# A whole transformer layer on eight cores: the 8-bit weights' rounding by two accumulating DMAs and two grids, with z's products, attention's end and grid work at other places

## The chip, the cores and the metric

The kernel runs on the eight NeuronCores of one Trainium2 chip, each with one sequence of the batch. Every core has the same program and its own copy of the weights; the cores exchange nothing. The metric is the device time of the slowest core in microseconds (us). Engines are named as in the profile: PE (TensorE), DVE (VectorE), ACT (ScalarE), POOL (GpSimd), SP (the queue that starts plain DMAs). Each works through its own list of instructions in order and waits on semaphores.

## The reference

For x of 8 sequences, 256 tokens, 256 features in float32:

```python
x = x + attn_a(ln(x))      # LN, multi-query attention (16 heads of 16, one k and v, causal), LN, MLP 256-1024-256 with gelu
x = x + ffn(ln(x))         # silu(h @ q8(gate) * s1) * (h @ q8(up) * s2), then @ q8(down) * s3; inner size 768
x = x + attn_b(ln(x))      # one head of 256, not causal, biases on q, k, v and the output
x = x + ffn(ln(x))         # the same ffn again
def q8(w): return w.astype(float8_e4m3fn).astype(w.dtype)     # rounding of the weights to 8-bit floats
```

## The kernel before

One sequence is two halves of 128 tokens (HALVES). Every matrix is split into a high and a low part in the type fp32r, and a product takes three passes (high by high, high by low, low by high). `ORDER` (line 54) is one list of steps by hand, `name.index`; every engine walks the same list and does its own share of each step, so the list fixes the order on all engines. `BANK` gives each step its PSUM banks, `WARM` filler matmuls with zeros. `ACT_PREP`, `DVE_PREP` and `POOL_PREP` say behind which step an engine does which piece of weight preparation; such a piece stands in the engine's list like any other instruction.

The steps around the change: `sm`, `mt`, `st`, `pv`, `ta`, `nrm` are the first attention (products, maxima, exponentials, values, transposes, normalisation), `ts`, `wo` its output projection, `bn2`, `var2`, `ln2`, `tr2` the second layer norm (DVE statistics, POOL's power for rstd at line 480, DVE `hn`, transposes on PE with the affine behind them), `fc`, `proj` the gelu MLP, `gu`, `down` the first 8-bit MLP, `tr4`, `vw`, `g`, `cq`, `sb`, `pt`, `out` the second attention, `gv`, `dv` the last MLP. In `proj` the products of chunk c wait for `wproj_lo` of that chunk (DVE, line 717) and for `mid_lo` of the gelu output (DVE, line 897, tile qst). `tw`, `mqk`, `wvo` join weight matrices of the second attention ahead of time; the third part of `wvo` holds bias products with one column each: shift and z.

The rounding of a weight matrix (gate, up, down, each in two chunks of 128 x 768) goes in stages. `m`: DVE masks the exponents of the weights into a bfloat16 tile, the grid (line 726). `g`: DVE turns it into minus 1.5 x 2^20 x the power of two, from a least value on (line 731). `s`: DVE subtracts this from the weight, in float32 and in place, which rounds it (line 735). `b`: POOL starts an accumulating DMA that adds the grid back (line 467). `c`, or the conversions on ACT (lines 535 and 538): two multiplications that treat the largest values as the 8-bit type does. Gate and down share one grid tile (`GRID_OF`), so down's `m` waits for gate's last accumulating DMA of the same chunk (`GRID_BEFORE`).

## Time and profile before

| | |
|---|---|
| time, median of 3 runs | 95.67 us (95.31 to 97.05) |
| profiled execution | 94.61 us |
| its span on the slowest core | 92.9 us (cores 90.8 to 92.9) |
| busy: PE, DVE, ACT, POOL | 89%, 77%, 65%, 38% |

The page shows the slowest core, core 5. The clock row is the TensorE clock granted, in tenths of full speed, over 40 equal slices of 2.32 us. DMA is the mean busy share of 16 engines. In the chain of waits each piece is what the end had to wait for. The MB and KB of a transfer are those of the larger side.

### The profile page before, as it was taken

How to read it: one execution, taken by the hardware profiler on the slowest of the kernel's cores; microseconds unless marked ns; L12 is line 12 of the kernel's file. 1: busy time of each engine (PE TensorE's matmuls, PEld its weight loads, DVE VectorE, ACT ScalarE, POOL GpSimd, SP SyncE). 2: the span in 40 equal slices, each digit the busy share in tenths (PEclk: the TensorE clock that was granted, in tenths of full speed). 3: DMA queues.
4: the chain of work that ended last, by engine and by line, in shares of the span. 5: the costliest groups of instructions: out<-in, count | busy, mean ns of one | idle time of the engine just before them, and what ended most of it. 6: DMA issues, size and time to landing. Idle time of an engine off the chain costs nothing.

```text
span 92.9 us, 1686 instructions; the slowest of 8 cores (90.8 to 92.9 us)
## 1 busy us (share of the span) xinstructions
PE 82.7 (89%) x549; PEld 65.1 (70%) x549; DVE 71.2 (77%) x175; ACT 60.2 (65%) x125; POOL 35.2 (38%) x57
## 2 busy tenths in 40 slices
PE   5967998998899998799999699999699989999960
PEld 1313886754433696599999299999599865699950
DVE  5689868997999887889999838968614879548860
ACT  5407579999968729989999868860324283368500
POOL 6579305978495737030504663104009004000000
PEclk9999999999999999999999999999958999999999
DMA  0799999999999999306000193000000000000002
GB/s 21 148 205 249 254 219 297 276 319 323 241 259 348 316 253 230 91 8 169 0 0 0 37 235 77 0 0 0 0 7 0 0 0 0 0 4 0 7 24 89
DMA packets 6681, 10.93 MB, mean 118 GB/s; under 512 B 784, under 2 KB 4112, under 8 KB 6672
## 3 DMA queue, kind: packets, MB, share of 16 engines
q1 hardware_dynamic: 5120, 7.15, 27.2%
q0 software_dynamic: 1552, 3.67, 18.0%
q8 instruction: 5, 0.08, 0.3%
q14 instruction: 4, 0.03, 0.1%
HBM read 6.88 MB, written 0.26 MB: 77 GB/s over the span
## 4 chain that ended last, share of the span: by engine, by line
PE 52%; DVE 20%; ACT 17%; DMA 4%; issue 3%; POOL 1%
PE bank L965 38%; PE bank L1021 4%; DMA x_in<-in_x 4%; PE bank L1043 3%; ACT wfc_raw L658 3%; ACT probs L625 2%; DVE grid L726 2%; ACT mid_hi L662 2%; DVE gate_raw L735 2%; ACT qst L613 2%; DVE bnst L768 2%; PE bank L1105 2%; DVE grid L731 1%; PE bank L1117 1%; DVE wproj_lo L717 1%
## 5 line engine op out<-in xcount | busy, mean ns | idle before, releaser
L1021 PE MATMUL bank<-zeros_b 128*128 128x512 bf16 x31 | 10.1, 472 | 1.8 <-DVE zeros_b L741 1.0
L480 POOL TENSOR_TENSOR rstd<-mv,neg_half 128x1 f32<-128x1 f32 x8 | 5.0, 628 | 15.9 <-DVE mv L772 15.7
L864 DVE TENSOR_REDUCE m<-bank 128x2 f32<-128x512 f32 (+1 forms) x12 | 7.5, 685 | 1.8 <-PE bank L1108 1.7
L911 DVE SCALAR_TENSOR_TENSOR wfc_raw<-bank,columns,wproj_raw 128x256 f32<-128x256 f32 x12 | 5.8, 483 | 3.7 <-ACT wproj_raw L672 3.1
L672 ACT ACTIVATE wproj_raw<-bank,columns 128x256 f32<-128x256 f32 x12 | 5.7, 476 | 3.1 <-PE bank L965 3.0
L625 ACT ACTIVATE probs<-bank 128x512 f32<-128x512 f32 x12 | 6.6, 597 | 1.1 <-PE bank L1137 0.8
L1021 PEld LDWEIGHTS bank<-zeros_b 128*128 128x128 bf16 x31 | 3.2, 112 | 5.7 <-issue 2.2
L595 ACT ACTIVATE in_hi<-bank 128x256 fp32r<-128x256 f32 x6 | 2.2, 383 | 6.6 <-PE bank L1043 6.6
L965 PE MATMUL bank<-down_8bit,mid_hi 128*128 128x256 f32 x24 | 5.8, 289 | 0.0
L1134 PE MATMUL bank<-qst,kst 128*128 128x512 f32 x12 | 5.0, 466 | 0.8 <-DVE qst L844 0.4
L965 PE MATMUL bank<-down_8bit,qst 128*128 128x256 f32 x24 | 5.5, 287 | 0.0
L521 POOL TENSOR_SCALAR_AFFINE_SELECT probs<-probs 128x512 f32<-128x512 f32 x6 | 4.6, 796 | 2.2 <-ACT probs L625 2.2
L965 PE MATMUL bank<-in_hi,gate_8bit 128*128 128x256 f32 x24 | 5.0, 287 | 0.6 <-ACT in_hi L595 0.6
L680 ACT ACTIVATE mid_hi<-wfc_raw 128x256 fp32r<-128x256 f32 x12 | 5.0, 413 | 0.7 <-DVE wfc_raw L911 0.6
L916 DVE TENSOR_TENSOR qst<-wfc_raw,mid_hi 128x256 fp32r<-128x256 f32 x12 | 5.0, 417 | 0.3 <-ACT mid_hi L680 0.3
L666 ACT ACT_TABLE_LOAD x4 | 5.1, 1283 | 0.1
L965 PE MATMUL bank<-in_lo,gate_8bit 128*128 128x256 f32 x24 | 4.9, 284 | 0.0
L965 PE MATMUL bank<-in_lo,up_8bit 128*128 128x256 f32 x24 | 4.8, 281 | 0.0
L965 PE MATMUL bank<-in_hi,up_8bit 128*128 128x256 f32 x24 | 4.8, 280 | 0.0
L965 PEld LDWEIGHTS bank<-down_8bit,mid_hi 128*128 128x128 f32 x24 | 4.4, 188 | 0.3 <-ACT mid_hi L680 0.3
L965 PE MATMUL bank<-in_hi,wfc_hi 128*128 128x256 f32 x16 | 4.0, 286 | 0.6 <-DVE in_hi L803 0.6
L965 PEld LDWEIGHTS bank<-in_hi,gate_8bit 128*128 128x128 f32 x24 | 3.7, 189 | 1.2 <-issue 1.2
(234 smaller groups left out, 271.7 us busy)
## 6 DMA issues: line engine op xcount, KB each, us to landing
wfc_raw<-in_wfc SPq DMA_DIRECT2D x1, 1024.0 KB, 9.8
wproj_raw<-in_wproj SPq DMA_DIRECT2D x1, 1024.0 KB, 18.1
wfc_lo<-wfc_raw POOLq DMA_DIRECT2D x2, 512.0 KB, 10.7
gate_raw<-in_gate_w SPq DMA_DIRECT2D x1, 768.0 KB, 13.8
up_raw<-in_up_w SPq DMA_DIRECT2D x1, 768.0 KB, 15.1
down_raw<-in_down_w SPq DMA_DIRECT2D x1, 768.0 KB, 19.1
gate_raw<-grid POOLq DMA_DIRECT2D x2, 384.0 KB, 6.6
up_raw<-grid_up POOLq DMA_DIRECT2D x2, 384.0 KB, 6.3
```

Source lines behind the costliest of these rows:

```text
L480: pool.tensor_tensor(rstd[:, i, c:c + 1], v, neg_half[:, :], ALU.pow).then_inc(rstd_ok[i], 1)
L521: pool.affine_select(out=blocks(probs[i][:, r, :], 4), in_=blocks(probs[i][:, r, :], 4), compare_op=ALU.is_ge, fill=0.0, base=0, pattern=[ ...
L625: act.activation(probs[i][:, r, :], bank(step, i, r)[:, :], ACT.Exp, scale=HD ** -0.5)\
L666: act.activation(scratch[:, :], ident[:, 0:1], NEXT_TABLE[key])
L672: act.activation(silu[:, S * t:S * t + S], bank(step, i, 2 * t)[:, 0:S], ACT.Silu, scale=col["gate_scale"][:, t:t + 1]).then_inc(silu_ok, 1)
L680: act.activation(mid_hi[:, t - 1, :], full[:, S * t - S:S * t], ACT.Copy).then_inc(fuse_hi, 1)
L864: dve.reduce_max(dst, src, axis=AX_X).then_inc(max_ok[i], 1)
L911: dve.scalar_tensor_tensor(out=full[:, f], in0=bank(step, i, 2 * t + 1)[:, 0:S], scalar=col["up_scale"][:, t:t + 1], in1=silu[:, f], op0=A ...
L916: dve.tensor_tensor(mid_lo[:, t - 1, :], full[:, S * t - S:S * t], mid_hi[:, t - 1, :].bitcast(F32), ALU.subtract).then_inc(fuse_lo, 1)
L965: ins = pe.matmul(o, sta, mov, start=(first and n == 0), stop=(last and n == len(products) - 1))
L1021: pe.matmul(bank(step, i)[:, :], zeros_b[:, :], zeros_b[:, :].unsqueeze(1).broadcast_to([P, 4, P]), start=True, stop=True)
L1134: ins = pe.matmul(b[:, :], keys, qst[:, 4 * g:4 * g + 4, tokens(min(i, 1))], start=True, stop=not masked)
```

## The change

The stage `s` is no longer a subtraction of tensors: DVE makes a second grid, the rounder, with the positive sign, in memory that is free by then (`rounder_chunk`: y and x_in for gate, probs0 for up and down). `b` is now an accumulating DMA that adds this rounder to the weight, and a new stage `r`, a second accumulating DMA, adds the negative grid when the first has landed. The pieces stand at other places in the lists: all of up's DVE work behind `raw.0`, down's behind `tr2.1` and in `fc`, and all `r` transfers in POOL's list behind `fc.0`. Down's `m` still waits for gate's last transfer, which is now `r`.

Beside this: `wvo` is cut in other pieces and placed otherwise; the shift products get a step of their own behind `ln4.1`, and z's products go to `z.0` and `z.1` beside `tr3`, are read out by ACT in `gu` and split by DVE behind `down`. In `tr2` ACT and DVE take one of two feature blocks each, for both halves. The load of the gelu table moves from `raw.1` to behind `ts.1`, one wfc chunk and one wproj chunk of ACT's to later places. Fillers stand ahead of `tr4.0`, behind it and behind `tr4.1` instead of only behind `tr4.1`. In `down` three early products of the second half are taken ahead instead of two.

```diff
-    st.2.01 pv.0 st.2.23 raw.0 pv.1 pv.2 ta.0 raw.1 ta.1 nrm.0 nrm.1 wvo.0.0 ts.0 ts.1
-    wo.0 bn2.0 wo.1 tw.0 var2.0 bn2.1 var2.1 ln2.0 ln2.1 sum.0 wvo.0.1 tr2.0 tr2.1 sum.1
-    fc.0 proj.0 mqk.0 bn3.0 var3.0 bn3.1 var3.1 ln3.0 ln3.1 tr3.0 tr3.1
-    gu.0 down.0 sc3.0 res3.0 bn4.0 sc3.1 res3.1 var4.0 bn4.1 var4.1 ln4.0 ln4.1 wvo.0.2 tr4.0 tr4.1 warm.9 vw.0
+    st.2.01 pv.0 st.2.23 raw.0 pv.1 pv.2 ta.0 raw.1 ta.1 nrm.0 nrm.1 ts.0 wvo.0.0 ts.1
+    wo.0 bn2.0 wo.1 tw.0 wvo.0.1 var2.0 bn2.1 var2.1 ln2.0 ln2.1 sum.0 tr2.0 tr2.1 wvo.0.2 sum.1
+    fc.0 proj.0 mqk.0 bn3.0 var3.0 bn3.1 var3.1 ln3.0 ln3.1 tr3.0 z.0 tr3.1 z.1
+    gu.0 down.0 sc3.0 res3.0 bn4.0 sc3.1 res3.1 var4.0 bn4.1 var4.1 ln4.0 ln4.1 shift.0 warm.8 tr4.0 warm.9 tr4.1 warm.10 vw.0
...
-WARM = {0: (0, 10), 1: (2, 4), 9: (7, 2),
+WARM = {0: (0, 10), 1: (2, 4), 8: (7, 2), 9: (5, 2), 10: (0, 1),
...
-        ("wo", 0): 3, ("wo", 1): 4, ("tr2", 0): 7, ("tr2", 1): (5, 2), ("fc", 0): (0, 1, 2, 7), ("proj", 0): (4, 3),
-        ("tw", 0): (0, 1), ("mqk", 0): 6, ("wvo", 0): (6, 6, 1), ("tr3", 0): 7, ("tr3", 1): 5, ("gu", 0): FFN_BANKS, ("down", 0): (4, 6),
+        ("wo", 0): 3, ("wo", 1): 4, ("tr2", 0): (7, 3), ("tr2", 1): (5, 2), ("fc", 0): (0, 1, 2, 7), ("proj", 0): (4, 3),
+        ("tw", 0): (0, 1), ("mqk", 0): 6, ("wvo", 0): (6, 6, 6), ("shift", 0): 1, ("tr3", 0): 7, ("tr3", 1): 5, ("gu", 0): FFN_BANKS, ("down", 0): (4, 6),
...
-ACT_PREP = {"start": ["wkv0"], "tr1.1": ["wq0"], "selq.0.2": ["wo0"], "sm.1": ["wfc0", "wfc1", "wfc2"],
-            "st.2": ["wfc3"], "tw.0": ["wproj0", "wproj1"], "tr2.1": ["wproj2", "wproj3"],
+ACT_PREP = {"start": ["wkv0"], "tr1.1": ["wq0"], "selq.0.2": ["wo0"], "sm.1": ["wfc0", "wfc1"],
+            "st.2.1": ["wfc2"], "st.2": ["wfc3"], "tw.0": ["wproj0"], "tr2.1": ["wproj1", "wproj2", "wproj3"],
             "fc.0": ["gate0", "gate1", "up0"]}
 
-DVE_PREP = {"var1.1": ["wkv"], "tr1.1": ["wq"], "sm.2": ["gate.m0", "gate.g0"],
-            "mt.2": ["gate.s0", "gate.m1", "gate.g1"], "raw.0": ["gate.s1", "up.m0", "up.g0", "up.s0"],
-            "tr2.1": ["up.m1", "up.g1", "up.s1", "wproj.l0"], "fc.0.0": ["wproj.l1"], "fc.0.1": ["wproj.l2"],
-            "fc.0.2": ["wproj.l3", "down.m0"], "fc.0.3": ["down.g0"], "fc.0": ["down.m1", "down.g1"],
-            "var3.0": ["down.s0"], "ln3.1": ["down.s1"]}
+DVE_PREP = {"var1.1": ["wkv"], "tr1.1": ["wq"], "sm.2": ["gate.m0", "gate.s0"],
+            "mt.2": ["gate.g0", "gate.m1", "gate.s1", "gate.g1"],
+            "raw.0": ["up.m0", "up.s0", "up.g0", "up.m1", "up.s1", "up.g1"],
+            "tr2.1": ["down.m0", "down.s0", "down.g0", "wproj.l0"], "fc.0.0": ["down.m1", "down.s1"],
+            "fc.0.1": ["wproj.l1"], "fc.0.2": ["wproj.l2"], "fc.0.3": ["wproj.l3", "down.g1"]}
 
 SHIFTED_LO = {"wo": 1, "wfc": 2}
 GRID_OF = {"gate": 0, "up": 1, "down": 0}
 GRID_BEFORE = {"down": "gate"}
-POOL_PREP = {"vp.0": ["wo0", "wfc0"], "st.1": ["gate.b0"], "raw.1": ["gate.b1", "wfc1", "up.b0"],
-             "fc.0": ["up.b1", "up.c1"], "var3.1": ["down.b0"], "tr3.1": ["down.b1", "down.c0", "down.c1"]}
+POOL_PREP = {"vp.0": ["wo0", "wfc0"], "st.1": ["gate.b0", "gate.b1"], "raw.1": ["up.b0", "wfc1", "up.b1"],
+             "fc.0": ["gate.r0", "gate.r1", "up.r0", "down.b0", "up.r1", "down.b1", "down.r0", "down.r1", "up.c1"],
+             "tr3.1": ["down.c0", "down.c1"]}
...
-        NEXT_TABLE = {("raw", 1): ACT.Gelu_apprx_tanh, ("proj", 0): ACT.Silu, ("down", 0): ACT.Exp, ("out", 0): ACT.Silu}
+        NEXT_TABLE = {("ts", 1): ACT.Gelu_apprx_tanh, ("proj", 0): ACT.Silu, ("down", 0): ACT.Exp, ("out", 0): ACT.Silu}
...
+        def rounder_chunk(name, n):
+
+            if name == "gate":
+                return flat((y, x_in)[n]).bitcast(BF16)[:, 0:KT * FF // 2]
+            at = KT * FF // 2 * (n + 2 * (name == "down"))
+            return flat(probs[0]).bitcast(BF16)[:, at:at + KT * FF // 2]
...
-                    pool.wait_ge(summed8[name], n + 1)
+                    if stage == "b":
+
+                        pool.wait_ge(rounder8[name], n + 1)
+                        pool.dma_start(chunk(raw[name], n), rounder_chunk(name, n), accum_op=ALU.add)\
+                            .then_inc(shifted8[name][n], 16)
+                        return
+                    pool.wait_ge(shifted8[name][n], 16)
+                    pool.wait_ge(grid8[name], n + 1)
                     pool.dma_start(chunk(raw[name], n), grid_chunk(name, n), accum_op=ALU.add)\
                         .then_inc(rounded8[name][n], 16)
...
-                    for k in range(KT)[i:]:
-                        act.wait_ge(*done(key, k * i))
-                        ins = act.activation(in_full[:, k, tokens(i)], norm_tile(step, i, k), ACT.Identity,
-                                             scale=col["ln2_g"][:, k:k + 1], bias=col["ln2_b"][:, k:k + 1])
-                    ins.then_inc(affine[i], 1)
-                    if i == 1:
-                        act.wait_ge(affine[0], 2)
-                        act.activation(in_hi[:, :, tokens(0)], in_full[:, :, tokens(0)], ACT.Copy)\
-                            .then_inc(affine_hi[0], 1)
+                    act.wait_ge(*done(key, i))
+                    act.activation(in_full[:, i, tokens(i)], norm_tile(step, i, i), ACT.Identity,
+                                   scale=col["ln2_g"][:, i:i + 1], bias=col["ln2_b"][:, i:i + 1]).then_inc(affine[i], 1)
...
+                            act.wait_ge(z_made, KT)
+                            act.activation(shift[:, KT + 1:2 * KT + 1], bank("proj", 0, 0)[:, H:H + KT], ACT.Copy)\
+                                .then_inc(z_raw_ok, 1)
...
-                    dve.wait_ge(grid8[name], n + 1)
-                    dve.tensor_tensor(whole, whole, g, ALU.subtract).then_inc(summed8[name], 1)
+                    dve.wait_ge(base2_begun, HALVES)
+                    dve.wait_ge(binade8[name], n + 1)
+                    dve.tensor_scalar(rounder_chunk(name, n), g, LEAST_BINADE, -MINUS_ROUNDER, ALU.max, ALU.mult)\
+                        .then_inc(rounder8[name], 1)
...
-                elif key == ("tr2", 1):
-
-                    dve.wait_ge(*done(key))
-                    dve.tensor_scalar(in_full[:, 0, tokens(i)], norm_tile(step, i, 0), col["ln2_g"][:, 0:1],
-                                      col["ln2_b"][:, 0:1], ALU.mult, ALU.add).then_inc(affine[i], 1)
-                    dve.wait_ge(affine[i], 4)
+                elif step == "tr2":
+
+                    c = 1 - i
+                    dve.wait_ge(*done(key, c))
+                    dve.tensor_scalar(in_full[:, c, tokens(i)], norm_tile(step, i, c), col["ln2_g"][:, c:c + 1],
+                                      col["ln2_b"][:, c:c + 1], ALU.mult, ALU.add).then_inc(affine[i], 1)
+                    dve.wait_ge(affine[i], 3 + i)
                     dve.tensor_copy(in_hi[:, :, tokens(i)], in_full[:, :, tokens(i)]).then_inc(affine_hi[i], 1)
-                    for j in range(HALVES):
+                    for j in range(HALVES) if i == 1 else ():
                         dve.wait_ge(*split_hi(step, j))
...
-                if key == ("tr4", 1):
-
-                    dve.wait_ge(shift_ok, 1)
+                if key == ("down", 0):
+
...
 
 
+                    r, c = parts[0], max(0, parts[0] - 1)
                     pe.wait_ge(loaded["wvb"], 16)
                     pe.wait_ge(loaded["wout"], 16)
-                    for r in parts:
-                        if r != 1:
-                            emptied(step, i, r)
-                        if r < KT:
-                            ins = accumulate([(bank(step, i)[:, H * r:H * r + H], raw["wvb"][:, k, P * r:P * r + P],
-                                               raw["wout"][:, k, :]) for k in range(KT)])
-                        else:
-                            o, b = bank(step, i, r), col["bqkvb"]
-                            accumulate([(o[:, 0:H], b[:, 2 * KT + k:2 * KT + k + 1].broadcast_to([P, P]),
-                                         raw["wout"][:, k, :]) for k in range(KT)])
-                            for t in range(KT):
-                                c = slice(P * t, P * t + P)
-                                accumulate([(o[:, H + t:H + t + 1], wqk[:, KT + k, c], b[:, k:k + 1])
-                                            for k in range(KT)])
-                                accumulate([(o[:, H + KT + 1 + t:H + KT + 2 + t], wqk[:, k, c],
-                                             b[:, KT + k:KT + k + 1]) for k in range(KT)])
-                            ins = accumulate([(o[:, H + KT:H + KT + 1], b[:, k:k + 1].broadcast_to([P, P]),
-                                               b[:, KT + k:KT + k + 1]) for k in range(KT)])
-                        ins.then_inc(pe_done[0], 1)
+                    if r == 0:
+                        emptied(step, i, 0)
+                    ins = accumulate([(bank(step, i)[:, H * c:H * c + H], raw["wvb"][:, k, P * c:P * c + P],
+                                       raw["wout"][:, k, :]) for k in ((0,), (1,), range(KT))[r]],
+                                     first=(r != 1), last=(r != 0))
+                    ins.then_inc(pe_done[0], 1)
+                if step == "shift":
+                    emptied(step, i)
+                    o, b = bank(step, i), col["bqkvb"]
+                    accumulate([(o[:, 0:H], b[:, 2 * KT + k:2 * KT + k + 1].broadcast_to([P, P]), raw["wout"][:, k, :])
+                                for k in range(KT)])
+                    for t in range(KT):
+                        accumulate([(o[:, H + t:H + t + 1], wqk[:, KT + k, P * t:P * t + P], b[:, k:k + 1])
+                                    for k in range(KT)])
+                    ins = accumulate([(o[:, H + KT:H + KT + 1], b[:, k:k + 1].broadcast_to([P, P]),
+                                       b[:, KT + k:KT + k + 1]) for k in range(KT)])
+                    ins.then_inc(pe_done[0], 1)
+                if step == "z":
+                    accumulate([(bank("proj", 0, 0)[:, H + i:H + i + 1], wqk[:, k, P * i:P * i + P],
+                                 col["bqkvb"][:, KT + k:KT + k + 1]) for k in range(KT)]).then_inc(z_made, 1)
...
+                    pe.wait_ge(z_raw_ok, 1)
                     for j in range(HALVES):
                         emptied(step, i, j)
                     for j in range(HALVES):
                         for t in range(MT_FF + 1):
-                            if t < MT_FF and (j == 0 or t > 1):
+                            if t < MT_FF and (j == 0 or t > 2):
                                 product(j, t, mid_hi, fuse_hi)
                             if t > 0:
                                 ins = product(j, t - 1, mid_lo, fuse_lo)
-                            if j == 0 and t in (4, 5):
-                                product(1, t - 4, mid_hi, fuse_hi)
+                            for early in {4: (0, 1), 5: (2,)}.get(t, ()) if j == 0 else ():
+                                product(1, early, mid_hi, fuse_hi)
```

## Rows read from the trace of the kernel before

**Rows 1.** The page: span, busy share, clock and DMA in 40 slices.
```profile
span 92.9 us, 1686 instructions; the slowest of 8 cores (90.8 to 92.9 us)
...
PE 82.7 (89%) x549; PEld 65.1 (70%) x549; DVE 71.2 (77%) x175; ACT 60.2 (65%) x125; POOL 35.2 (38%) x57
...
PEclk9999999999999999999999999999958999999999
DMA  0799999999999999306000193000000000000002
```

**Rows 2.** Spans and mean granted clock of single cores.
```profile
core 0: 90.8 us, clock 1.000
...
core 5: 92.9 us, clock 0.982
```

**Rows 3.** Chain of waits, core 5: start, length, engine, tile, line.
```profile
53.37 12.20 PE bank L965 x96
65.57 0.29 PE bank L1043 x2
...
79.47 0.22 PE bank L1043 x2
```

**Rows 4.** The same chain on core 0.
```profile
65.06 0.29 PE bank L1043 x2
...
77.36 0.22 PE bank L1043 x2
```

**Rows 5.** Stretch of core 5: length, busy PE, PEld, DVE, ACT, POOL, clock, DMA.
```profile
66.80:70.40 3.60, 3.60 (x16) 3.36 (x17) 0.92 (x4) 0.72 (x3) 0.58 (x1) 0.53 0.02 5
```

**Rows 6.** DVE in order of time, core 5: start, length, engine, line, operation.
```profile
25.38 0.99 DVE L726 TENSOR_SCALAR grid<-gate_raw 128x768 int16<-128x768 int16 x1
...
27.71 0.95 DVE L735 TENSOR_TENSOR gate_raw<-gate_raw,grid 128x768 f32<-128x768 f32 x1
...
29.16 0.36 DVE L731 TENSOR_SCALAR grid_up<-grid_up 128x768 bf16<-128x768 bf16 x1
...
38.75 0.55 DVE L726 TENSOR_SCALAR grid_up<-up_raw 128x768 int16<-128x768 int16 x1
...
42.14 0.69 DVE L717 TENSOR_TENSOR wproj_lo<-wproj_raw,wproj_hi 128x512 fp32r<-128x512 f32 x1
...
51.77 0.54 DVE L781 TENSOR_SCALAR hn<-bank,mv,rstd 128x256 f32<-128x256 f32 x1 [0.25 <-POOL rstd L480]
...
65.08 0.41 DVE L781 TENSOR_SCALAR hn<-att_raw,mv,rstd 128x256 f32<-128x256 f32 x1 [0.16 <-POOL rstd L480]
```

**Rows 7.** POOL in order of time, core 5.
```profile
30.81 1.15 POOL L467 DMA_DIRECT2D up_raw<-grid_up  x1
...
41.00 0.90 POOL L467 DMA_DIRECT2D up_raw<-grid_up  x1 [4.40 <-DVE up_raw L735]
44.53 1.25 POOL L463 TENSOR_SCALAR up_8bit<-up_raw 128x768 fp32r<-128x768 f32 x1 [2.64 <-DMA up_raw<-grid_up]
...
51.19 0.55 POOL L480 TENSOR_TENSOR rstd<-mv,neg_half 128x1 f32<-128x1 f32 x1 [0.24 <-DVE mv L772]
```

**Rows 8.** Landings of up_raw, core 5, then 4; POOL's queue, 35.6 to 38.
```profile
DMA to landing us min/median/max: 3.4/9.2/15.1
...
DMA to landing us min/median/max: 3.4/7.3/12.7
...
q0 software_dynamic: 228, 0.53, 100.4%
```

**Rows 9.** PE in order of time, core 5 (PEld: a weight load).
```profile
43.93 0.19 PEld L965 LDWEIGHTS bank<-wproj_hi,mid_hi 128*128 128x128 f32 x1
...
49.75 1.89 PE L965 MATMUL bank<-wqk 128*128 128x256 f32 x8
...
63.28 1.84 PE L965 MATMUL bank<-columns,wqk 128*128 128x1 f32 x16
...
66.78 0.89 PE L1021 MATMUL bank<-zeros_b 128*128 128x512 bf16 x2 [0.72 <-DVE in_lo L823]
```

More of the change, by code:

```diff
@@ L218, in norm_tile @@
         def norm_tile(step, i, k):
-            return bank(step, 1, k)[:, 0:P] if i == 1 else bank(step, 0)[:, P * k:P * k + P]
+            return bank(step, i, k)[:, 0:P] if parts_of(step, i) == KT else bank(step, i)[:, P * k:P * k + P]
         loaded = {n: sem(f"loaded_{n}") for n in list(shapes) + list(shapes8) + ["columns", "rows"]}
@@ L229, in build @@
         grid8 = {n: sem(f"grid8_{n}") for n in shapes8}
-        summed8 = {n: sem(f"summed8_{n}") for n in shapes8}
+        rounder8 = {n: sem(f"rounder8_{n}") for n in shapes8}
+        shifted8 = {n: [sem(f"shifted8_{n}_{c}") for c in range(2)] for n in shapes8}
         rounded8 = {n: [sem(f"rounded8_{n}_{c}") for c in range(2)] for n in shapes8}
@@ L295, in build @@
         shift_ok, z_hi_ok, z_ok, cq_ok, mbc_ok = sem("shift_ok"), sem("z_hi_ok"), sem("z_ok"), halves("cq_ok"), halves("mbc_ok")
-        bvo_ok, bout_ok = sem("bvo_ok"), sem("bout_ok")
+        bvo_ok, bout_ok, z_made, z_raw_ok = sem("bvo_ok"), sem("bout_ok"), sem("z_made"), sem("z_raw_ok")
         sel_ok, kst_ok, qst_first, qst_ok = sem("sel_ok"), sem("kst_ok"), sem("qst_first"), sem("qst_ok")
@@ L329, in last_read @@
             if step == "wvo":
-                return (wvo_ok, wvo_ok, bvo_ok)[r], 1
+                return wvo_ok, 1
+            if step == "shift":
+                return bvo_ok, 1
             if step == "tw":
@@ L343, in last_read @@
             if step in AFFINE:
-                return affine[i], int(step[2]) * (i + 1)
+                return affine[i], i + 1 if step == "tr1" else 3 + i
             if step in SPLITS:
@@ L636, in _ @@
                 if key == ("tr2", 1):
-                    act.wait_ge(*done(("wvo", 0), 1))
+                    act.wait_ge(*done(("wvo", 0), 2))
                     act.activation(flat(wvo_hi), bank("wvo", 0)[:, :], ACT.Copy).then_inc(wvo_hi_ok, 1)
                 if key == ("tr4", 1):
-                    act.wait_ge(*done(("wvo", 0), 2))
-                    act.activation(shift[:, :], bank("wvo", 0, 2)[:, H:H + 2 * KT + 1], ACT.Copy).then_inc(shift_ok, 1)
+                    act.wait_ge(*done(("shift", 0)))
+                    act.activation(shift[:, 0:KT + 1], bank("shift", 0)[:, H:H + KT + 1], ACT.Copy).then_inc(shift_ok, 1)
                 if key == ("vw", 0):
-                    act.activation(bvo, bank("wvo", 0, 2)[:, 0:H], ACT.Copy).then_inc(bvo_ok, 1)
+                    act.activation(bvo, bank("shift", 0)[:, 0:H], ACT.Copy).then_inc(bvo_ok, 1)
                 if key == ("raw", 1):
@@ L881, in _ @@
                         .then_inc(cur_ok[1][i], 1)
-                if key == ("tr4", 1):
-                    dve.wait_ge(shift_ok, 1)
+                if key == ("down", 0):
+                    dve.wait_ge(z_raw_ok, 1)
                     z = shift[:, KT + 1:2 * KT + 1]
@@ new lines, in _ @@
+                    if r == 0:
[4 more added lines that the diff above has]
+                    ins.then_inc(pe_done[0], 1)
+                if step == "shift":
+                    emptied(step, i)
[8 more added lines that the diff above has]
+                    ins.then_inc(pe_done[0], 1)
```

## The prediction, made before the changed kernel was run

> **What bounds the kernel now.** I read the page first [rows 1]. TensorE (PE) is busy 89% of the span, so outside the phases between layers every microsecond is set by its order of products, and what can be gained lies where it waits or runs slowly. Two things stand out: the granted clock falls in slices 33 and 34 of a core that otherwise runs at full clock, and the DMA engines are busy without a break until about 38 us and then nearly idle. The means by core [rows 2] say that the clock row is not common to all: core 0 held its clock and ended 2.1 us before core 5. The chain of waits of core 5 [rows 3] beside that of core 0 [rows 4] shows where: at the transposes after the first 8-bit MLP (65.57 and 65.06) core 0 is 0.51 us ahead, at the transposes before the last MLP (79.47 and 77.36) it is 2.11 ahead. The stretch of 3.6 us after 66.8 has the clock at 0.53 [rows 5]. So the fall costs 2.11 - 0.51 = 1.6 us. Then I read VectorE (DVE) [rows 6], GpSimd (POOL) [rows 7], the transfers [rows 8], and PE where it enters the projection and attention's end [rows 9].
>
> **The rounding, in DVE time.** Each of six weight chunks now has three DVE operations: mask (0.55), grid (0.36), and an f32 subtraction of grid from weight (0.95) [rows 6]. The subtraction goes; a second grid-like operation (0.36) takes its place: 0.59 us less for each, 3.5 us in all. Not all of it is on the path. The short operations double while POOL works on SBUF (the mask at 25.38 took 0.99), so between 24.5 and 27.1, where POOL clears probabilities, four short ones replace a subtraction, a mask and a grid and end at about the same time. Behind it, six short ones (2.5) replace the late gate subtraction, mask, grid and subtraction (2.7): attention's normalisation comes 0.2 us earlier. The affine of the second layer norm loses one of the three ACT pieces and one ACT copy, but DVE gets them ahead of its own, and the larger part of wvo's products and the sums now stand between the last transpose and the first fc product; I take 0 to 0.2 gain for this block, and count 0, since the next item waits for a transfer and swallows it.
>
> **The rounding, in transfers.** Instead of one accumulating transfer a chunk there are two, six more of 384 KB on POOL's queue. A transfer is served behind those issued before it: the transfer of the first up chunk, issued at 30.81, landed 9.2 us later, at 40.0, though one issued at 41.00 into an idle queue landed after 3.4 [rows 7, 8]. In the saturated stretch the queue moved 0.53 MB in 2.4 us [rows 8], that is 1.75 us for a chunk of 0.39 MB. Up to 40.0 the queue has the same bytes before and after (wo, wfc, two gate chunks, one up chunk), only in another order. New behind them are: up.b1, which lands at 41.75, gate.r0 at 43.5, gate.r1 at 45.25, up.r0 47.0, down.b0 48.75, up.r1 50.5, down.b1 52.25. On core 4 the same up transfer landed 1.9 us sooner after its issue [rows 8], so all of these may be 1.9 earlier: on both cores the queue's bytes are nearly through when that landing comes, and what it waits for is a straggling engine. The Trainium skill ("DMA: Bandwidth & Descriptors", Latency and other measured facts) says that two of the sixteen engines are usually slower under GpSimd's transfers; by that the lag stays, and the later times are the right ones.
>
> **Who waits for that.** DVE's list after the second layer norm now begins with down's mask, which overwrites the gate grid and so waits until gate.r0 has landed. DVE comes there at 38.75 [rows 6] and stands until 43.5 (core 4's pace: 41.6). Behind that instruction in its queue are wproj_lo of chunk 0, every gelu_lo and all other wproj_lo. After the wait come three short operations (1.25), wproj.l0 (0.6, from one 0.69 long that overlaps the next) at 45.3, gelu_lo (0.6), two short ones (0.87), gelu_lo, wproj.l1 at 47.9; then l2 at 49.1 and l3 at 50.3. PE loads weights for the first product that needs l0 at 43.93 [rows 9]; now l0 is there in time. It stands 1.4 us, does 8 passes of 0.12 (0.95; all 96 from 53.37 on take at most 12.20/96 = 0.127 [rows 3]), stands until 47.9, and waits a little again for l3; eight products of the first half and 14 of the second follow, and the projection ends at 52.95 instead of 49.75, where the next products start [rows 9]: hn's second half by this way ends at 54.8, against 51.77 + 0.54 = 52.31 [rows 6].
>
> POOL is later still. Its list holds down.r0, down.r1 and the up conversion ahead of both rstd of the third layer norm. down.r1 can be issued when down.b1 has landed (52.25), takes 0.90, the conversion 1.25, two rstd 0.55 each, hn 0.5 [rows 6, 7]: 56.0, that is 3.7 later than now. With core 4's landings it is 54.1, 1.8 later. I take the middle, **+2.8 us**, since both sorts of core are in the program and the one that now ends last has the late landings. The 0.2 from attention is lost in this wait. z's first two products (4 passes for each, 0.115 a pass: 1.84 for 16 [rows 9]) lie in the wait of PE for hn and for in_hi: nothing. If hn came in time, the first four would delay the second transposes by up to 0.45.
>
> **The end of the first 8-bit MLP and attention's start.** One more early product in down fills a gap of 0.12; DVE is the bound there, so 0. PE's work between down and the transposes loses 8 one-column passes (0.9). Now it is still in them when hn's second half is ready at 65.08 + 0.41 = 65.49 [rows 6]; the warm-up fills stand behind in_lo at 66.78 and take 0.44 at full clock [rows 9], so that vw begins at 67.2. After: the two transposes start at about 65.0 and 65.65, with fills ahead and between, in_hi's second half is done at 66.4 and vw starts at 66.55: **-0.65 us**. z's read-out and split cost ACT 0.2 in a pipeline with gaps, and DVE 0.35 in its wait for down: 0. If that cover is missing, 0.2 to 0.5.
>
> **The clock.** In the 4 us before the fall PE had four wide passes and four transposes, and between them 20 one-column passes, 16 of them 1.84 us long [rows 9]. After, half of the z and shift passes are gone and four or five 512-column fills stand there instead. I count the fall as avoided: **-1.6 us**, bounds -1.6 and 0; core 0 held its clock even before, so the stretch is near the edge and a little more work should be enough.
>
> **The sum** on core 5: 92.9 + 2.8 - 0.65 - 1.6 = 93.45, that is +0.55. The profiled execution took 94.61, the median of the runs shown is 95.67, 1.06 above it; I put the difference on the median: **96.2 us** (in the profiled execution 95.2).
>
> **Rivals.**
> *The clock falls in the new place.* In the 4.05 us from 43.9 PE would have 0.95 us of products: no more wide work than before the fall at 66.8. At half the clock a pass takes 0.24 instead of 0.12; 18 passes to l3 cost some 2 more, of which the wait for POOL hides 0.5 to 1.2, and the tail of the projection adds another 0.3 to 1.5. Or the fall at 66.8 stays (+1.6). Both give +1.0 to +2.4 over the forecast: 97.2 to 98.6. For it: core 5 fell after a stretch in which PE was never without some instruction for long. Against: with core 4's landings the gaps are 1.35 and 0.4 only. [...] Chance 0.30.
> *The new transfers are hidden (faster).* If gate.r0 lands by about 40.5, DVE's slack against PE covers the rest and POOL reaches rstd in time; then the sum is 92.9 - 0.3 - 0.65 - 1.6 = 90.35, on the median 93.1 (92.3 to 94.2). It needs a queue that serves chunks in under 0.5 us each, or a laggard that catches up and idle engines that run faster than the 1.75. For it: 1.9 us of spread between cores, and DMA engines that are free after 38. Against: the transfer into the idle queue still took 3.4. Chance 0.27.
> *POOL's issues are held up.* The added DVE operations are of the short kind that collides with POOL [rows 6]. If each delays an issue by 0.4, only the last two are not behind the queue: +0.8, 97.0. The issues at 30.81 and 41.00 took 1.15 and 0.90, so a delay of this size has been seen once. The Trainium skill ("SBUF — State Buffer", SBUF: two separate sides) says that GpSimd cannot write descriptors while such an operation runs. Chance 0.03.
>
> **Chances.** The forecast has 0.40, its own range 95.0 to 97.6. Two per cent, about what a measurement here can tell from no change, is 93.8 to 97.6. Faster: 0.24 of the hidden case. Slower: 0.26 of the clock case and 0.04 of the forecast's edge. Same: the rest, 0.46. The range that leaves 0.2 out is 92.9 to 98.3.
>
> **What would show it.** DVE's mask of down (line 726 before) idle for 3 to 5 us on a transfer into gate_raw; PE idle before products with wproj_lo; POOL's rstd of the third norm behind the up conversion, at 52 or later; the first gate product near 56 instead of 53.4; a clock row without the gap near 67; vw 0.65 earlier after down's end. The prediction is wrong if gate.r0 lands before 40.5, or if the clock row has a new gap near 46.

## The result, and the profile after

| | kernel before | changed kernel |
|---|---|---|
| median of the runs taken side by side | 96.28 us (95.31 to 97.05, 4 runs) | 98.75 us (97.72 to 99.4, 4 runs) |
| ratio | | 1.032, 95% interval 1.021 to 1.043 |
| profiled execution, its slowest core | 94.61, 92.9 us | 97.72, 95.9 us |

The ratio compares only fast executions, without those in which one half of the chip's cores ran at a lower clock or the time was over 1.5% above the best, so it is not the quotient of the two medians. The changed kernel is slower by 3%. The prediction was 96.2 us against 95.67, and its range ended at 98.3. The page of the changed kernel shows core 2, beside [rows 1]:

```profile
span 95.9 us, 1710 instructions; the slowest of 8 cores (90.9 to 95.9 us)
PE 83.9 (88%) x552; PEld 66.2 (69%) x552; DVE 67.5 (70%) x177; ACT 59.5 (62%) x124; POOL 39.1 (41%) x63
PEclk9999999999999999999655999999999999999999
```

VectorE (DVE) has 3.7 us less to do (71.2 before). The fall of the clock near 67 us is gone, and there is a new one in slices 20 to 22, which are 45.6 to 52.7 us: the stretch in which the projection runs. DVE's list around it, beside [rows 6]:

```profile
37.20 0.76 DVE L824 TENSOR_TENSOR in_lo<-in_full,in_hi 128x256 fp32r<-128x256 f32 x2
43.95 0.56 DVE L741 TENSOR_SCALAR grid<-down_raw 128x768 int16<-128x768 int16 x1 [6.00 <-DMA gate_raw<-grid]
44.62 0.36 DVE L751 TENSOR_SCALAR probs<-grid 128x768 bf16<-128x768 bf16 x1
44.90 0.35 DVE L746 TENSOR_SCALAR grid<-grid 128x768 bf16<-128x768 bf16 x1
45.17 0.69 DVE L732 TENSOR_TENSOR wproj_lo<-wproj_raw,wproj_hi 128x512 fp32r<-128x512 f32 x1
...
47.91 0.68 DVE L732 TENSOR_TENSOR wproj_lo<-wproj_raw,wproj_hi 128x512 fp32r<-128x512 f32 x1
```

DVE stands 6.0 us in front of down's mask, and the first two pieces of `wproj_lo` come at 45.17 and 47.91; before, the first came at 42.14. TensorE (PE) on the same core, in order of time, stands twice on them:

```profile
45.91 0.38 PE L983 MATMUL bank<-wproj_hi,mid_hi 128*128 128x256 f32 x1 [2.46 <-DVE wproj_lo L732]
48.64 0.58 PE L983 MATMUL bank<-wproj_hi,mid_hi 128*128 128x256 f32 x1 [0.91 <-DVE wproj_lo L732]
```

The two stretches, columns as in [rows 5]:

```profile
43.20:48.50 5.30, 2.07 (x11) 1.57 (x9) 4.33 (x9) 5.21 (x9) 2.59 (x3) 0.78 0.50 120
48.50:55.00 6.50, 6.36 (x37) 6.36 (x38) 4.00 (x9) 2.87 (x4) 2.87 (x5) 0.65 0.92 223
```

PE works 2.07 of 5.3 us, with the mean granted clock at 0.78 of 2.4 GHz, and in the 6.5 us behind it the clock is 0.65 on the mean, so it was at 1.2 GHz for most of them. GpSimd (POOL), to set beside [rows 7]:

```profile
46.12 0.92 POOL L485 DMA_DIRECT2D up_raw<-grid_up  x1
...
52.43 0.86 POOL L485 DMA_DIRECT2D down_raw<-grid  x1 [2.60 <-DMA down_raw<-probs]
53.36 0.84 POOL L474 TENSOR_SCALAR up_8bit<-up_raw 128x768 fp32r<-128x768 f32 x1
54.73 0.56 POOL L498 TENSOR_TENSOR rstd<-mv,neg_half 128x1 f32<-128x1 f32 x1 [0.53 <-DVE mv L789]
```

Here POOL waits 0.53 us for DVE's statistics of PE's result, so PE is the later of the two; on core 0, where the clock stayed up, the rstd at 54.02 follows the up conversion without a pause, so POOL is the later.

**The eight cores can be compared with each other.** The span and the mean clock, for three of them:

```profile
core 0: 93.9 us, clock 1.000
core 1: 90.9 us, clock 1.000
core 2: 95.9 us, clock 0.964
```

The mask of down starts, by DVE's list of each core, at 43.70 on core 0, 40.58 on core 1, 43.95 on core 2, 42.65 on core 3 (span 92.9, clock 1.000). On the three at full clock the span is the mask's start plus 50.20, 50.32 and 50.25: a transfer that lands 3.1 us later ends the core 3.0 later. On core 2 it is plus 51.95, 1.7 us more than core 0, whose mask is as late. Cores 4, 5 and 7, each at 0.982, have 51.5, 51.6 and 51.7; core 6, at 0.998, has 50.6.

How long PE stands does not decide alone whether the clock falls. By PE's list of each core, it stood 1.66 + 1.52 us at the two pieces on core 0, 1.10 + 1.53 on core 3 and 1.73 + 1.72 on core 6, and these kept their clock through the projection; cores 2, 5 and 7 lost it after 2.46 + 0.91, 1.43 + 1.71 and 1.46 + 1.72, and core 4 after a single 1.52. The first stretch on core 4, then on core 6:

```profile
43.20:48.50 5.30, 3.31 (x20) 3.10 (x20) 5.19 (x10) 5.21 (x9) 3.33 (x4) 0.84 0.85 201
```

```profile
43.20:48.50 5.30, 2.18 (x17) 1.78 (x15) 4.34 (x9) 5.17 (x10) 2.56 (x3) 1.00 0.43 102
```

### The profile page after: what moved, and what is told of

Same layout as the page of the kernel before. It is cut to its first block, busy times and chain, and to the rows that moved or that the text cites. A ratio compares the mean times of both kernels' runs of the same rounds, so it can differ in the third digit from the quotient of the medians.

```text
span 95.9 us, 1710 instructions; the slowest of 8 cores (90.9 to 95.9 us)
## 1 busy us (share of the span) xinstructions
PE 83.9 (88%) x552; PEld 66.2 (69%) x552; DVE 67.5 (70%) x177; ACT 59.5 (62%) x124; POOL 39.1 (41%) x63
## 4 chain that ended last, share of the span: by engine, by line
PE 61%; DMA 12%; DVE 10%; ACT 9%; issue 4%; POOL 1%; DVEq 0%; POOLq 0%
PE bank L983 42%; DMA gate_raw<-grid 8%; PE bank L1039 4%; DMA x_in<-in_x 3%; PE bank L1061 3%; PE bank L1170 3%; ACT probs L637 2%; PE bank L1152 2%; ACT qst L625 2%; PE bank L1123 1%; PE bank L1135 1%; DVE qst L915 1%; POOL rstd L498 1%; DVE grid L741 1%; PE bank L1126 1%
## 5 line engine op out<-in xcount | busy, mean ns | idle before, releaser
L1039 PE MATMUL bank<-zeros_b 128*128 128x512 bf16 x34 | 10.7, 452 | 1.0 <-DVE zeros_b L758 1.0
L498 POOL TENSOR_TENSOR rstd<-mv,neg_half 128x1 f32<-128x1 f32 x8 | 4.4, 553 | 17.4 <-DVE mv L789 17.2
L983 PE MATMUL bank<-wproj_hi,mid_hi 128*128 128x256 f32 x16 | 6.0, 382 | 3.4 <-DVE wproj_lo L732 3.4
L983 PEld LDWEIGHTS bank<-wproj_hi,mid_hi 128*128 128x128 f32 x16 | 4.4, 274 | 3.9 <-DVE wproj_lo L732 3.9
L983 PE MATMUL bank<-wproj_lo,mid_hi 128*128 128x256 f32 x16 | 5.7, 364 | 0.0
L741 DVE TENSOR_SCALAR grid<-down_raw 128x768 int16<-128x768 int16 x2 | 1.1, 555 | 6.0 <-DMA gate_raw<-grid 6.0
L539 POOL TENSOR_SCALAR_AFFINE_SELECT probs<-probs 128x512 f32<-128x512 f32 x6 | 4.0, 698 | 2.2 <-ACT probs L637 2.2
## 6 DMA issues: line engine op xcount, KB each, us to landing
down_raw<-in_down_w SPq DMA_DIRECT2D x1, 768.0 KB, 25.4
```

The lines of the kernel that those rows point to most:

```text
L498: pool.tensor_tensor(rstd[:, i, c:c + 1], v, neg_half[:, :], ALU.pow).then_inc(rstd_ok[i], 1)
L539: pool.affine_select(out=blocks(probs[i][:, r, :], 4), in_=blocks(probs[i][:, r, :], 4), compare_op=ALU.is_ge, fill=0.0, base=0, pattern=[ ...
L983: ins = pe.matmul(o, sta, mov, start=(first and n == 0), stop=(last and n == len(products) - 1))
L1039: pe.matmul(bank(step, i)[:, :], zeros_b[:, :], zeros_b[:, :].unsqueeze(1).broadcast_to([P, 4, P]), start=True, stop=True)
```

## Experiments: the two halves of the change

**The moves alone.** The rounding stages, the places of the weight pieces in DVE's and POOL's lists and their semaphores are those of before; wvo, shift, z, tr2 and the fillers are as changed. Of the edit, the stage `s`:

```diff
...
-    dve.tensor_scalar(rounder_chunk(name, n), g, LEAST_BINADE, -MINUS_ROUNDER, ALU.max, ALU.mult)
+    dve.tensor_tensor(whole, whole, g, ALU.subtract).then_inc(summed8[name], 1)
...
```

What was written ahead of it, for this and for the opposite, the kernel before with only the new rounding:

> The changed kernel with the rounding as before (float32 subtraction on DVE, one accumulating transfer a chunk, the places in DVE's and POOL's lists as before); wvo, shift and z products, second norm's affine, gelu table, fillers and early products as changed. Theory (the loss is all in the rounding's transfers): 1.5 to 2.5 us below before, clock 1.0 at 63 to 71 us on all cores, vw about 0.5 us sooner behind down. Rival (the new places of z, wvo or the affine cost something): equal to before or slower, with PE later at the first fc product or at the third norm's second transposes.

> The kernel before with only the rounding changed (two accumulating transfers, two grids, their places in DVE's and POOL's lists). Theory: carries the whole loss, the mask of down waits 3 to 6 us for a transfer, and the clock can fall both in the projection and near 70: 3.5 to 6 us above before, 0.5 to 2.5 above the changed kernel. Rival (the loss comes from the combination with the new PE order): less than 2 us above before.

The moves alone: 93.09 us, ratio 0.9755 (0.968 to 0.983), and again in a later comparison:

> The kernel with the old rounding and all the other moves again, beside the changed kernel with VectorE's list set late, on the same chip. If the new rounding is worth what it takes off VectorE once it is placed where nothing waits for it, this kernel is 0.2 to 0.6 us slower than that one; if the added transfers cost more than VectorE's 3.5 us of work bring, it is 0.3 to 0.8 us faster, as the separate runs suggest (0.9755 against 0.9802, their intervals overlap).

93.19 us, 0.9751 (0.972 to 0.978). (The kernel beside which it was to be set, with VectorE's list alone set late, came out at 1.068, see below, so this is only a repeat.) The rounding alone: 99.75 us, 1.046 (1.037 to 1.055), in the range that was expected. So the change is two changes of opposite sign. Added up they make +2.1%, at the lower end of the 2.1 to 4.3% measured for both together. The clock row of the moves alone:

```profile
PEclk9999999999999999999999999999999999999998
```

All eight cores end between 90.0 and 90.4; before, they lay between 90.8 and 92.9.

## Experiments: what the mask waits for

**A tile of its own.** Down's grid in a part of probs2, so that its mask overwrites nothing that gate still needs.

```diff
-GRID_OF = {"gate": 0, "up": 1, "down": 0}
-GRID_BEFORE = {"down": "gate"}
+GRID_OF = {"gate": 0, "up": 1, "down": 2}
+GRID_BEFORE = {}
...
-        grids = [grid, sb("grid_up", [P, KT * FF], BF16)]
+        grids = [grid, sb("grid_up", [P, KT * FF], BF16),
+                 probs[2][:, :, :].rearrange("p a n -> p (a n)").bitcast(BF16)[:, 0:KT * FF]]
```

> The changed kernel, but down's grid has memory of its own (the probabilities of the last attention unit, free by then), so that its mask no longer waits for gate's last transfer. Theory (the wait): DVE's mask of down starts at 37 to 38 us without idle time, wproj_lo of chunk 0 is there before PE wants it at 43, PE is not starved in the projection and its clock stays at 1.0 there. POOL's list is unchanged, so the third norm's rstd still stands behind down.r1, which waits for a transfer that lands at 49 to 52, and starts at 51 to 54; PE then idles ahead of the first 8-bit MLP instead of in the projection. Time: 1 to 3 us less than the changed kernel, that is 0 to 1.5 us above before. Rival (the twelve transfers themselves slow the engines and loads, whoever waits): PE stays starved or the projection is as late as in the changed kernel, time within 0.7 us of it.

98.06 us, ratio 1.027 (1.021 to 1.034), against 1.032 (1.021 to 1.043) for the changed kernel: the 1 to 3 us expected did not come, and no gain can be told from noise. The mask of core 4 of this kernel:

```profile
45.36 0.56 DVE L742 TENSOR_SCALAR probs<-down_raw 128x768 int16<-128x768 int16 x1 [4.24 <-DMA down_raw<-in_down_w]
```

It now waits for the load of down's weights itself, on all eight cores (masks between 38.75 and 45.36, 41.47 on the mean; 42.91 in the changed kernel). So behind the wait for the shared tile stood a second one. In the changed kernel the load is issued at 18.11 on core 2 and lands 25.4 us later, at 43.5, while gate.r0 lands at 43.9; on the other seven cores it was there 1.5 to 7.3 us before their masks began. How much a tile of its own frees therefore depends on how late this load happens to come on a core. Part of the rest is POOL: on core 6 the mask began at 39.28, PE had no gap in the projection, and then stood 1.92 for the third norm's hn, behind POOL's last `down.r1` at 50.23.

**The tile and POOL's order.** The same, with up's transfers ahead of down's and down's `r` behind `var3.1`.

```diff
...
-    "fc.0": ["gate.r0", "gate.r1", "up.r0", "down.b0", "up.r1", "down.b1", "down.r0", "down.r1", "up.c1"],
+    "fc.0": ["gate.r0", "gate.r1", "up.r0", "up.r1", "down.b0", "down.b1", "up.c1"],
+    "var3.1": ["down.r0", "down.r1"],
...
```

> As the one before (own grid for down), and POOL issues down's last two transfers behind the third norm's rstd instead of ahead of it, and up's last transfer ahead of down's first. Theory (two waits, on gate.r0 by DVE and on down.b1 by POOL): both are gone, rstd of the third norm at 49.5 to 51, first gate product near 53; what is left is the gain of the rest of the change, no fall of the clock near 67 and 0.5 us less between down and vw: 1.5 to 3 us below before, 4 to 5 below the changed kernel. Rival (transfers as such cost the time): at most 1 us below the own-grid kernel and not below before.

Its executions were scattered (95.4 to 100.5, median 97.53), so there is no ratio, and the 1.5 to 3 us below before did not come in the median. The cores of one execution show what is left. On cores 1, 2, 4 and 7 down's load was there in time and DVE did not stand for it; cores 0, 3, 5 and 6 waited 3.88 to 5.76 us. Spans of cores 2 and 6, and the mask on core 6:

```profile
core 2: 89.8 us, clock 1.000
...
core 6: 95.5 us, clock 0.982
```

```profile
43.40 0.56 DVE L742 TENSOR_SCALAR probs<-down_raw 128x768 int16<-128x768 int16 x1 [5.76 <-DMA down_raw<-in_down_w]
```

On core 2 nothing stood, and its span is that of the moves alone (90.0 to 90.4): on this core, without the waits, the new rounding costs nothing that shows. Cores 1, 4 and 7 ended at 91.0, 91.3 and 90.5; they had come to the second norm's last transposes 0.3 to 0.9 us after core 2, which is about half of the difference, and the rest stays open.

**Two transfers less.** The first transfer of each chunk of up is left out, and up's grid is written as zeros, so that this kernel leaves out the rounding of up's weights. All of DVE's instructions stay.

```diff
-    "raw.1": ["up.b0", "wfc1", "up.b1"],
+    "raw.1": ["wfc1"],
...
-                    pool.wait_ge(shifted8[name][n], 16)
+                    if name != "up":
+                        pool.wait_ge(shifted8[name][n], 16)
...
+                    grid_factor = 0.0 if name == "up" else MINUS_ROUNDER
...
```

> The changed kernel without the first of the two transfers for each chunk of up (0.79 MB less into the accumulating queue), and with up's grid written as zeros, so that up's weights go into 8 bits without being rounded first: that part of the computation is left out. Every instruction of VectorE stays. If the queue sets the times at 1.75 us a transfer, the transfers of gate land 3.5 us earlier (gate.r0 near 40.3 in place of 43.9), down's load, which shares the engines, also lands 2 to 4 us earlier, the mask of down is done by 41 to 42, the projection starves for under 1 us, and the time is 93 to 95.5 us. If other traffic or the wait for DVE's own work sets them, gate.r0 still lands after 43 and the time stays at 98 to 99.

93.44 us, 0.979 (0.973 to 0.985). The mask on core 0, 43.70 in the changed kernel:

```profile
41.14 0.56 DVE L742 TENSOR_SCALAR grid<-down_raw 128x768 int16<-128x768 int16 x1 [2.19 <-DMA gate_raw<-grid]
```

Over the eight cores it starts at 40.28 on the mean, 42.91 in the changed kernel: 2.6 us for two transfers, where the forecast's 1.75 each makes 3.5. On seven of the eight cores PE no longer stands in the projection for more than 0.5 us. The load of down, which is on another queue, takes 18.7 us from issue to landing on the mean of the cores (14.2 to 23.2); in the changed kernel it takes 21.3 (17.2 to 25.4), with the moves alone 19.9, and before 17.2. That is one execution of each and a wide spread of cores, so how much of it the added transfers cause stays open.

## Experiments: the clock

**Fillers where PE starves.** Ten products of 512 columns ahead of the projection's first piece, five ahead of its second; the waits stay.

```diff
...
+                    fill(10)
                     for j in range(HALVES):
                         whole(j, 0)
+                    fill(5)
...
```

> The changed kernel with ten filler products of 512 columns ahead of the first piece of the projection and five ahead of its second, where TensorE stood 2.46 and 0.91 us; nothing else differs, and VectorE's wait for the transfers is as before. Theory A1 (the wait itself costs about 3 us and the fallen clock on top of it costs another 1.5 to 2.5, since the rest of the projection ran at 0.65 of the clock): the stretch behind the gaps runs at the full clock, and the time is 96 to 97.2 us. Theory A2 (the clock's fall costs nothing that another wait would not have taken, because POOL's transfers set the rate): the clock stays up and the time is the changed kernel's, 98 to 99.

97.07 us, 1.013 (1.008 to 1.018): 1.9 of the 3.2 per cent are the clock's (the two intervals do not overlap), and 1.3 are left that fillers don't bring back. Of the 48 cores of six executions of the changed kernel 30 have a mean clock below 0.99; of the 80 of ten executions with the fillers, 5. Two cores with the same late mask, 43.69 on core 1 of this kernel and 43.95 on core 2 of the changed one, end at

```profile
core 1: 94.2 us, clock 1.000
```

and at 95.9. This is the first rival of the prediction, shown by giving PE work and nothing else.

**The moves without their fillers.** Slots 8, 9 and 10 empty.

```diff
-    8: (7, 2), 9: (5, 2), 10: (0, 1),
+    8: (7, 0), 9: (5, 0), 10: (0, 0),
```

> The kernel with the old rounding and all the other moves (93.1 us), with the filler products of the attention's end and of the stretch ahead of z's products (the warm slots 8, 9 and 10) taken out. It tells how much of that kernel's gain rests on the fillers keeping the clock up. If they carry it: the granted clock falls in the 4 us behind the gaps and the time is 94.5 to 96 us. If the order of the work carries it: 92.5 to 93.7, with the clock at 1.0 throughout.

96.19 us as median (94.3 to 101.5, no ratio), 3 us above the same kernel with them. Of 80 cores 66 have a mean clock below 0.99; with the fillers it was 7 of 80 in the two comparisons. Cores 2 and 5 of one execution, then the stretch behind the gap on each, core 5 first:

```profile
core 2: 94.5 us, clock 0.946
...
core 5: 91.3 us, clock 1.000
```

```profile
67.50:71.00 3.50, 3.50 (x32) 3.50 (x32) 1.80 (x6) 1.61 (x4) 1.86 (x3) 1.00 0.00 0
```

```profile
68.00:72.00 4.00, 4.00 (x21) 4.00 (x21) 1.61 (x5) 1.52 (x4) 2.14 (x3) 0.50 0.00 0
```

Core 5 starts `vw` at 67.24 and needs 24.1 us from there to its end, exactly as core 5 of the kernel with fillers (65.93 to 90.0). Core 2 starts it at 66.26 and needs 28.2. From the last products of down to `vw` it is 4.56 us on core 5 here, and 4.57 with the fillers. At full clock the fillers thus change nothing, neither ahead of `vw` nor behind it; what they keep away is 4.2 us on the slowest core. Six of the eight cores here need 25.5 us or more behind `vw`.

**The fillers alone**, in the kernel before:

```diff
-wvo.0.2 tr4.0 tr4.1 warm.9 vw.0
+wvo.0.2 warm.8 tr4.0 warm.9 tr4.1 warm.10 vw.0
```

> The kernel before with nothing added but the five filler products of the changed kernel around the transposes behind the attention's end (slots 8, 9 and 10); z's products and the rounding stay where they were. If the fillers alone keep the clock up behind the gaps near 67 us: 1 to 1.8 us below before, 93.8 to 94.6, and the moves of z and of the attention's end are worth the 0.7 to 1.5 left to the 93.1 of the kernel with all moves and the old rounding. If the moves carry the gain: 95 to 95.7, no difference.

94.77 us, 0.9925 (0.990 to 0.995): 0.7 us of the 2.3. Its core 5 still has the fall, only earlier:

```profile
65.00:67.50 2.50, 2.50 (x14) 1.69 (x15) 0.75 (x2) 0.18 (x1) 0.45 (x1) 0.67 0.00 0
67.50:71.00 3.50, 3.36 (x20) 2.50 (x19) 1.48 (x5) 1.35 (x6) 0.00 (x0) 0.75 0.00 0
```

A mean of 0.67 over 2.5 us and of 0.75 over 3.5 makes 3.4 us at 1.2 GHz, as much as the 0.53 over 3.6 us of [rows 5]. The other seven cores have no fall behind `vw`: they need 24.1 to 24.4 us from there to their end, where six of the eight cores before needed 25.5 to 25.9. But the fillers now cost time themselves. From the last products of down to `vw` these seven need 5.27 us and core 5 6.54, against 4.85 to 5.07 before.

So neither does it alone. The fillers hold the clock on most cores, and the moves make the room in which they cost nothing. With the moves z's products, which have one column each, are gone from this place; whether that also helps the clock was not tried apart.

## Experiments: the two lists

**Both late.** On DVE down's mask and grids stand behind `wproj.l2` and later; on POOL both of up's `r` come first and down's transfers last.

```diff
-            "tr2.1": ["down.m0", "down.s0", "down.g0", "wproj.l0"], "fc.0.0": ["down.m1", "down.s1"],
-            "fc.0.1": ["wproj.l1"], "fc.0.2": ["wproj.l2"], "fc.0.3": ["wproj.l3", "down.g1"]}
+            "tr2.1": ["wproj.l0"], "fc.0.0": ["wproj.l1"], "fc.0.1": ["wproj.l2"],
+            "fc.0.2": ["wproj.l3", "down.m0", "down.s0"], "fc.0.3": ["down.g0"],
+            "fc.0": ["down.m1", "down.s1", "down.g1"]}
...
-             "fc.0": ["gate.r0", "gate.r1", "up.r0", "down.b0", "up.r1", "down.b1", "down.r0", "down.r1", "up.c1"],
-             "tr3.1": ["down.c0", "down.c1"]}
+             "fc.0": ["gate.r0", "gate.r1", "up.r0", "up.r1", "down.b0", "up.c1"],
+             "var3.1": ["down.b1", "down.r0", "down.r1"], "tr3.1": ["down.c0", "down.c1"]}
```

> The changed kernel, with the mask and the two grids of down moved behind the products of the projection's weights in VectorE's list (mask and first grid of chunk 0 at fc.0.2, the rest at fc.0.3 and fc.0) and the transfers of down issued behind those of up; both transfers of up go first. Theory A (the mask of down stands until about 43.9 us on VectorE, behind it the four wproj_lo pieces, TensorE starves twice, and its clock falls after the gaps): the pieces are ready before TensorE wants them, the projection runs at full clock and ends near 50, and the time is 92 to 94.5 us, near the 93.1 of the kernel with the old rounding. Theory B (it is the added transfers themselves, through what they do to other loads and to the last chunk of down, that cost the time): down's last conversion comes 3 to 6 us later than now, TensorE waits ahead of down's product, and the time stays above 96.5.

93.63 us, 0.980 (0.973 to 0.988). No transfer was taken out; the waits remain, with nothing behind them that PE needs soon. Its cores end between 90.3 and 92.1 at a clock of 0.998 or more. What is late next is down's own end; this is the chain of core 2, the slowest:

```profile
52.38 3.43 DMA down_raw<-probs
56.09 4.36 DMA down_raw<-grid
60.52 0.84 POOL down_8bit L475
61.40 4.59 PE bank L984 x35
```

PE waits 0.7 us for that conversion. The expectation's rival B had the place right and the size wrong by far.

**DVE's list late alone**, and **POOL's alone**:

> The changed kernel with VectorE's list alone set late (the mask of down behind the products of the projection's weights, as in the kernel with down set late); GpSimd's list is the changed kernel's. Theory A (what cost the time is VectorE standing in front of the four wproj_lo pieces): 93 to 94.3 us, the same as with both lists late, though GpSimd may stand for down's first transfer and so bring up's last transfer and the last normalisation later by up to 1 us. Theory C (GpSimd, standing in its own list for transfers ahead of the normalisation's rstd, costs as much): 95 to 97.5.

> The changed kernel with GpSimd's list alone set late (both transfers of up ahead of down's, down's second half behind the third normalisation's variance); VectorE's list is the changed kernel's. Theory A: VectorE still stands until gate.r0 has landed near 43.9, TensorE starves, and the time stays within a microsecond of the changed kernel, 97.5 to 99. Theory C: 94 to 96.5.

DVE alone: 101.97 us, 1.068 (1.063 to 1.073), the slowest kernel of all, with half of the edit that gains 5%. POOL and PE of its core 2:

```profile
47.14 0.86 POOL L481 DMA_DIRECT2D down_raw<-probs  x1 [7.78 <-DVE probs L752]
47.98 1.08 POOL L486 DMA_DIRECT2D up_raw<-grid_up  x1
...
56.12 1.08 POOL L499 TENSOR_TENSOR rstd<-mv,neg_half 128x1 f32<-128x1 f32 x2
```

```profile
57.32 0.69 PE L1062 MATMUL bank<-ident,hn 128*128 128x128 f32 x2 [5.56 <-DVE hn L799]
```

POOL stands 7.78 us for down's rounder, with up's last transfer, the rest of down's transfers and both rstd behind it; PE then stands 5.56 and runs at a clock of 0.50 from 56 to 64. My expectation named this cost and put it at up to 1 us. The rstd came at 56.12, 4.8 us later than the 51.34 on core 2 of the kernel with both lists late, and the fallen clock came on top: the two kernels are 8 us apart.

POOL alone: 98.96 us, 1.035 (1.032 to 1.038), the changed kernel's time. The third norm's rstd no longer stands behind down's last transfers there, and nothing is gained, so DVE's wait and the clock behind it are enough to make the loss. The converse, that POOL's list would cost nothing if DVE did not wait, does not follow: in the kernel with down's own tile PE stood 1.92 us for it on core 6.

## Why the prediction was wrong, point by point

- **The rounding in DVE time**: 3.5 us forecast, 3.9 measured by the busy sums with the rounding alone (71.2 to 67.3); the moves give 0.4 back (71.6). Right in kind, a little low.
- **The rounding in transfers**: right in the places on cores 2 and 4, and one was missing. On core 2 up.b1 landed at 42.1 (41.75 forecast), gate.r0 at 43.9 (43.5), gate.r1 at 45.4 (45.25), up.r0 at 46.7 (47.0). On core 4 the mask began at 41.72, where the text had 41.6. The prediction called the later times the right ones, though its sum took the middle; five of the eight cores had the later ones, core 4 had the earlier one, and core 1 was earlier than either (40.58). Missing was that the load of down can come as late as gate.r0, as it did on core 2, so that the tile was not the only thing to wait for. It did not change the sum, but the tile alone repaired brought nothing that could be measured.
- **Who waits for that**: DVE's stand, wproj.l0 at 45.3 (45.17) and l1 at 47.9 (47.91), PE's two gaps, and POOL behind down.r1 are all there. The term was mis-sized: "I take the middle, +2.8" lies between 1.8 and 3.7, but a program ends with its slowest core, and five of the eight had their mask at 43.28 or later. The measured term, between the moves alone (0.9755) and the changed kernel with fillers (1.013), is 3.75% of 95.6, 3.6 us; the late end of the two was the right one. The forecast had POOL as the last of the waits; on core 0 it is, on core 2 it is PE.
- **The clock in the projection**: the step that failed. The forecast gave it nothing and left it to the first rival at 0.30. Its own late landing had PE stand 1.4 us and then again until 47.9, and I let core 4's short gaps speak against the fall. Core 2 stood 2.46 + 0.91 us and lost its clock, but so did core 4 after 1.52, while cores 0, 3 and 6 stood 2.6 to 3.5 and kept it: with a program that ends with its slowest core, one that falls is enough. The fillers measured the term: 1.032 to 1.013, 1.8 us.
- **The end of the first 8-bit MLP, and the clock there**: -0.65 and -1.6, 2.25 in all, against 2.3 measured for the moves alone. The first was too large: from the start of down's last products to vw, core 5 had 4.93 us before (62.19 to 67.12) and has 4.55 (66.34 to 70.89), a gain of 0.4. The second was right: from vw to the end core 5 needed 25.8 us before and needs 24.0 now; core 0, which held its clock before, needed 24.3, so 1.5 of the 1.8 are the clock's. The forecast counted the fillers and the moves as one; the fillers bring 0.7 us of the 2.3 without the moves, and the moves without the fillers bring nothing in the median.
- **The sum**: 2.8 - 0.65 - 1.6 = 0.55 became 3.6 - 2.3 + 1.8 = 3.1. The three measured terms add up to the result by construction, since each is a difference of neighbouring ratios. What the experiments add is that each has its sign and its cause.
- **The rivals**: the first came true in its first form, with the fall at 66.8 gone and a new one in the projection, at the upper end of its 97.2 to 98.6 and a little over it, because its +1.0 to +2.4 stood on a middle that was too low. The hidden-transfers rival gave 93.1 for a kernel in which nothing waits; with both lists late it was 93.63, with the moves alone 93.09. The second agreement is in part luck, since that kernel has none of the added transfers.
- **POOL's issues held up** (0.03): nothing in the runs speaks for it. The last two issues, the ones that the prediction named, took 0.86 us each on core 2 (at 48.96 and 52.43), against 0.90 for the one at 41.00 before.

The best kernel of the study is the one with the moves and the old rounding, 93.1 us. The new rounding with both lists late comes to 0.980 against 0.9755 and 0.9751, with intervals that overlap; that it gains anything at all, though DVE has 3.9 us less to do, was not shown.

## What to carry to other kernels

An instruction that waits for a transfer should stand behind everything in its engine's list that others need soon, and the list of the engine that issues the transfer has to be moved with it: half the move took the ratio from 1.032 to 1.068, the whole of it to 0.980. When cores differ in a landing, the sum goes with the late one. And where a forecast has TensorE stand as it did here, 1.4 to 3.5 us in all, price the clock behind it in the same line as the stall: with stalls of much the same length, four of the eight cores lost their clock and four kept it. Fillers belong where the engine waits anyway; in the kernel before they delayed `vw` by 0.2 to 0.4 us, with the moves by nothing.

## What the runs showed that was not expected

- A load of 768 KB, issued between 15.5 and 19.8 us while the engines were busy, took from 14.2 to 20.4 us on the cores of one execution of the kernel before, and from 17.2 to 25.4 in the changed one. A landing read on one core is a sample of a range of 6 to 8 us.
- The fall of the clock is a thing of single cores. In the kernel with the moves and without their fillers, with the same instructions and nearly the same gaps, one core keeps 1.000 and another has 0.946, and the price behind vw was 1.5 us for cores at 0.981 (25.6 against 24.1), 3.1 for the one at 0.963 and 4.2 for the one at 0.946. A program that waits for all eight pays the largest.
